# The down product of eleven row pairs as seven block products, in two parts between the column blocks of the next pair

## The chip, the cores and the metric

The kernel runs on the 8 cores of one Trainium2 chip. Each core has five engines that work in parallel, each on its own list of instructions, in order: TensorE (PE in the profile, its weight loads PEld), VectorE (DVE), ScalarE (ACT), GpSimd (POOL) and SyncE (SP, which here only starts transfers). They wait for each other on semaphores. Every core computes one of eight sequences of 4096 rows with the same program. The metric is the device time in microseconds (us) of the slowest core. Matmuls write PSUM, which has eight banks of 128 x 512 float32 here; everything else lives in SBUF, 128 partitions wide.

## The reference

For each of 8 sequences (4096 rows of 1024) the reference computes an attention block, a layer norm, and then this feed-forward block with a second layer norm; the change touches only the feed-forward block.

```
def _weight_quant(w):
    scale = 1.0 / jnp.clip(jnp.mean(jnp.abs(w)), 1e-05)
    wq = jnp.clip(jnp.round(w * scale), -1.0, 1.0) / scale
def _act_quant(x):
    scale = 127.0 / jnp.clip(jnp.max(jnp.abs(x), axis=-1, keepdims=True), 1e-05)
    xq = jnp.clip(jnp.round(x * scale), -128.0, 127.0) / scale
def _bitlinear(x, w):
    return jnp.einsum('bsi,oi->bso', _act_quant(x), _weight_quant(w))
gate = jax.nn.silu(_bitlinear(x, w_gate))
up = _bitlinear(x, w_up)
y = _bitlinear(gate * up, w_down)
x = _layernorm(x + y, axis=-1)
```

The weights become -1, 0 or 1 and the activations whole numbers up to 127. Sums and differences of a few of either are still small whole numbers, which fp16 (activations) and fp8 (weights) hold exactly. That is why products of sums can stand in for products of the blocks, with no rounding.

## The kernel before

The attention block takes the first 730 us or so and isn't touched. After it the rows are worked off in 16 pairs of 128-row chunks; n is the pair whose gate and up products are computed, m = n - 1 the pair whose down product is computed beside it, k = 0 or 1 the chunk in a pair.

**A pair on TensorE.** The inner width of 4096 is cut into 8 column blocks p of 512. From pair 2 on, the gate and up products of both chunks are computed for each p as seven products instead of eight (`p1` to `p7`, lines 840 to 871), each of 4 matmuls, in the order p1(p), p5(p), p4(p-1), p6(p), p2(p), p3(p-1), p7(p). The sums of activations they need are `xS1`, `xS2` and `xS4` (`x_sums`, line 1106, VectorE); the sums of weights are `wT2`, `wT3` and `wT4`, made once. After the eight blocks comes `down(m, n)` (line 902): 128 matmuls that multiply the previous pair's hidden rows `hqT` with the down weights, in four banks. The last two gate and up products, p4(n, 7) and p3(n, 7), sit behind its first matmuls. The last pair has `down_last`.

**Banks.** Two sets of four banks, a, c, b, e, alternate from block to block (`SETS[(p + n) % 2]`). In a block, ScalarE copies the bank a to b after p1 (`copy_b`), copies e away after p5 (`copy_q`), and applies silu to a (`silu0`) and b (`silu1`). VectorE forms c (`add_c`) between p6 and p7, updates ht1 (`add_d`) after p7, and multiplies up into gate (`mul0`) after p3. GpSimd multiplies for chunk 1 (`mul1`). TensorE waits for `copy_b` before p6, for `add_c` before p7 and for `add_d` before p4.

**Quantising a pair.** VectorE takes maxima over 1024 columns (`h_max`, j = 0 to 3 for each chunk), makes a scale (`h_scales`), ScalarE scales and rounds 1024 columns each (`h_scale`), VectorE turns them to fp16 (`h_round`, into one of four buffers `hq`), and SyncE starts a transposing transfer (`h_T`) into `hqT`. All eight pieces are done while `down(m, n)` runs. Then VectorE adds the result to the residual (`residual`, 4 operations of 512 columns), and `stats` and `normalise` finish the rows, which `y_store` writes out.

**Transfers.** The down weights lie in HBM as fp8 (`w8_hbm`) and come through four ring buffers of 512 KB, eight loads for a pair (`ring_load`). SyncE's list is one queue: a transfer that waits for its semaphore holds up all behind it. In a pair it has two transposes of the next input (`x_T`), the eight ring loads and eight `h_T`, two loads of the next rows (`load`), two stores and two residual loads (`r2_load`).

Of the kernel before, what the change touches and what calls it, by code (L numbers as in the profile page):

```python
# [126 lines left out]


def build_program():
# [22 lines left out]
    with ExitStack() as st:
# [121 lines left out]
        gsc = [hq[i].ap().bitcast(F32) for i in range(2)]  # L274
# [1353 lines left out]
```

## Time and profile before

| | us |
|---|---|
| median of 3 runs | 1968.74 (1967.72 to 1969.67) |
| profiled execution, its time | 1970.73 |
| its span on the slowest core (core 5) | 1969.2 |
| spans of the 8 cores | 1948.4 to 1969.2 |
| TensorE busy in the span | 1876.2 (95%) |
| VectorE busy | 1210.5 (61%) |
| ScalarE busy | 946.9 (48%) |
| GpSimd busy | 383.2 (19%) |

The span runs from the first to the last instruction of the slowest core. A busy share is an average over the whole span. A matmul of 512 columns is shown 0.38 us long, but the next starts before it has ended, so what a product costs is read from the distance between starts. In square brackets behind a row of the timeline stands how long the engine had been idle and what ended that.

### The profile page before, as it was taken

The numbers are of one execution on the slowest core, as the hardware profiler recorded it, in microseconds if no ns is written. First come the engines' busy times: TensorE is split into PE (matmuls) and PEld (weight loads), VectorE is DVE, ScalarE is ACT, GpSimd is POOL, SyncE is SP. The second block draws the span as 40 slices with busy tenths as digits, with TensorE's granted clock in tenths as the row PEclk, the third lists the DMA queues.
The fourth block names the chain that finished last, engine by engine and source line by source line (L and its number), as shares of the span: only waits on it lengthen the run. The fifth ranks groups of instructions, "written<-read, shape, count | busy, mean of one in ns | idle before, by whom it ended". The sixth has DMA issues, their size and how long they took to land.

```text
span 1969.2 us, 40446 instructions; the slowest of 8 cores (1948.4 to 1969.2 us)
## 1 busy us (share of the span) xinstructions
PE 1876.2 (95%) x14882; PEld 1026.5 (52%) x14882; DVE 1210.5 (61%) x1836; ACT 946.9 (48%) x1261; POOL 383.2 (19%) x476
## 2 busy tenths in 40 slices
PE   4898999999999788999999999999999999999997
PEld 4666777777776533444444444444444444444443
DVE  0364656787878667975655655656556556556553
ACT  1475677677676533333444444435344434444340
POOL 2011112243221173311211211111111112112110
PEclk9999999999999899999999999999999999999998
DMA  9979898788877625166266374473562653653645
GB/s 144 231 199 275 248 283 251 231 255 258 226 208 178 181 64 134 48 166 131 89 161 136 100 166 109 127 161 102 145 150 87 169 132 85 161 134 106 152 93 167
DMA packets 260193, 317.38 MB, mean 161 GB/s; under 512 B 176928, under 2 KB 201632, under 8 KB 255904
## 3 DMA queue, kind: packets, MB, share of 16 engines
q1 hardware_dynamic: 210720, 193.14, 37.8%
q0 software_dynamic: 49280, 121.65, 24.7%
q8 instruction: 123, 2.02, 0.4%
q14 instruction: 70, 0.57, 0.1%
HBM read 251.82 MB, written 37.75 MB: 147 GB/s over the span
## 4 chain that ended last, share of the span: by engine, by line
PE 88%; DMA 6%; DVE 2%; issue 2%; ACT 1%; POOL 1%; SPq 0%; DVEq 0%; POOLq 0%; ACTq 0%
PE pb L827 24%; PE pb L919 15%; PE pb L643 11%; PE pS L827 7%; PE pb L656 5%; PE pb L757 4%; PE pb L767 3%; PE pD L919 3%; PE pS L919 3%; PE pD L827 2%; DMA wk_sb<-wk 2%; PE pb L690 2%; PE pb L886 1%; DMA xTb<-xT 1%; PE pb L733 1%
## 5 line engine op out<-in xcount | busy, mean ns | idle before, releaser
L919 PE MATMUL pb<-ring,hqT 128*128 128x512 fp8e4 x1408 | 390.9, 379 | 0.0
L577 POOL TENSOR_TENSOR ht<-ht,hq 128x512 f32<-128x512 f32 x112 | 141.7, 1265 | 476.9 <-ACT hq L1480 476.9
L827 PE MATMUL pb<-wgs,xA 128*128 128x512 fp8e4 x896 | 229.9, 379 | 0.0
L919 PEld LDWEIGHTS pb<-ring,hqT 128*128 128x128 f16 x1408 | 137.8, 98 | 166.7 <-issue 3.1
L1501 ACT ACTIVATE ht<-ht,cons,qm 128x1024 f32<-128x1024 f32 x128 | 148.7, 1231 | 95.8 <-DVE qm L1198 89.3
L1143 DVE TENSOR_TENSOR ht<-pb,ht 128x512 f32<-128x512 f32 x128 | 88.4, 691 | 148.5 <-ACT ht L1461 98.1
L827 PE MATMUL pb<-wus,xS 128*128 128x512 fp8e4 x672 | 172.4, 379 | 0.0
L1461 ACT ACTIVATE ht<-pb,cons,xsc 128x512 f32<-128x512 f32 x128 | 99.7, 779 | 145.3 <-PE pb L827 103.0
L643 PE MATMUL pb<-xTb,wq_sb 128*128 128x128 bf16 x2048 | 127.6, 226 | 37.7 <-DMA wq_sb<-wq 23.7
L1206 DVE TENSOR_SCALAR hq<-ht 128x1024 f16<-128x1024 f32 x128 | 87.3, 693 | 120.9 <-DMA hqT<-hq 88.3
L1178 DVE TENSOR_REDUCE amp<-ht 128x1 f32<-128x1024 f32 x128 | 154.9, 1210 | 2.1 <-issue 0.2
L643 PEld LDWEIGHTS pb<-xTb,wq_sb 128*128 128x128 bf16 x2048 | 122.2, 102 | 41.1 <-issue 38.3
L827 PEld LDWEIGHTS pb<-wgs,xA 128*128 128x128 f16 x896 | 87.7, 98 | 105.7
L643 PE MATMUL pb<-xTb,wk_sb 128*128 128x128 bf16 x2048 | 120.2, 219 | 2.2 <-DMA wk_sb<-wk 1.5
L1068 DVE TENSOR_TENSOR x_c<-x_c,pb 128x512 f32<-128x512 f32 x64 | 43.5, 687 | 121.0 <-PE pb L757 121.0
L656 PE MATMUL pb<-wv_sb,xTb 128*128 128x512 bf16 x512 | 117.6, 383 | 0.0
L643 PEld LDWEIGHTS pb<-xTb,wk_sb 128*128 128x128 bf16 x2048 | 114.6, 98 | 5.7 <-issue 2.6
L1060 DVE TENSOR_TENSOR bts<-pb,trium_sb 128x512 bf16<-128x512 f32 x128 | 79.5, 684 | 61.0 <-PE pb L690 61.0
L827 PE MATMUL pS<-wT,xA 128*128 128x512 fp8e4 x448 | 114.9, 379 | 1.6 <-DVE pb L1158 0.5
L827 PE MATMUL pb<-wT,xA 128*128 128x512 fp8e4 x448 | 114.9, 379 | 1.6 <-DVE pb L1158 0.4
L757 PE MATMUL pb<-wo_sb,oT 128*128 128x512 bf16 x512 | 115.7, 379 | 0.0
L1488 ACT COPY pb<-pb 128x512 f32<-128x512 f32 x56 | 32.0, 571 | 160.4 <-PE pb L827 160.4
(180 smaller groups left out, 3091.8 us busy)
## 6 DMA issues: line engine op xcount, KB each, us to landing
ring<-w_hbm SPq DMA_DIRECT2D x128, 512.0 KB, 4.6
x_c<-x SPq DMA_DIRECT2D x32, 512.0 KB, 8.5
s_hbm<-x_c SPq DMA_DIRECT2D x32, 512.0 KB, 6.2
s1x<-s_hbm SPq DMA_DIRECT2D x32, 512.0 KB, 3.7
r2t<-s_hbm SPq DMA_DIRECT2D x32, 512.0 KB, 5.6
y<-r2t SPq DMA_DIRECT2D x32, 512.0 KB, 2.7
wgs<-wg POOLq DMA_DIRECT2D x12, 1024.0 KB, 27.0
p0in<-wu POOLq DMA_DIRECT2D x24, 512.0 KB, 7.4
```

What stands on the lines that cost most here:

```text
L577: eng.tensor_tensor(hsl, hsl, gsc[p % 2], ALU.mult).then_inc(p_m1, 1)
L643: mm = eng.matmul(b[:, pp * 128:(pp + 1) * 128], w_sb[:, ic * D + p * 128:ic * D + (p + 1) * 128], xTb[c // 2 % 2][:, ic * 256 + xo:ic * 2 ...
L656: mm = eng.matmul(b[:], xTb[c // 2 % 2][:, ic * 256 + xo:ic * 256 + xo + 128], wv_sb[:, ic * D + r * 512:ic * D + r * 512 + 512], start=(i ...
L757: mm = eng.matmul(b[:], oT[:, p * 128:(p + 1) * 128], wo_sb[:, p * D + r * 512:p * D + r * 512 + 512], start=(p == 0), stop=(p == 7))
L827: mm = eng.matmul(bank[:], xo[:, x0 + ic * 128:x0 + (ic + 1) * 128], wsb[:, w0 + ic * step:w0 + ic * step + 512], start=first and ic == 0, ...
L919: mm = eng.matmul(bk[r][:], hqT[k][:, kt * 128:(kt + 1) * 128], ring[l % 4][:, wo_:wo_ + 512], start=(kt == 0), stop=(kt == 31))
L1060: eng.tensor_tensor(dst[:, g * 512:(g + 1) * 512], pb[BANK[kind, c, g]][:], trium[:], ALU.mult).then_inc(out_sem, 1)
L1143: eng.tensor_tensor(hsl, up[:], hsl, ALU.mult).then_inc(v_m0, 1)
L1178: eng.reduce_max(amp[:, 4 * k + j:4 * k + j + 1], ht[k][:, j * 1024:(j + 1) * 1024], axis=AX.X, apply_absolute_value=True).then_inc(v_am, 1)
L1206: eng.tensor_scalar(hq[g % 4][:], ht[k][:, j * 1024:(j + 1) * 1024], -MAGIC, None, ALU.add).then_inc(v_q2, 1)
L1461: eng.activation(ht[0][:, p * 512:(p + 1) * 512], gate[:], AF.Silu, bias=CZERO, scale=xsc[:, 2 * (c % 4):2 * (c % 4) + 1]).then_inc(s_g0, 1)
L1501: eng.activation(hsl, hsl, AF.Identity, bias=CMAGIC, scale=qm[:, k:k + 1]).then_inc(s_q1, 1)
```

## The change

The down product of pair m is cut into two parts, by halves of the inner width: part 0 (j = 0, 1) is done between column blocks 3 and 4 of pair n, part 1 (j = 2, 3) behind block 7. Each part adds its share to the residual on its own. So the pieces of pair m are now quantised one by one during blocks 0 to 3 of pair n, and only the pieces j = 0 right behind the block 7 that makes them.

For m = 4 to 14 a part is seven products of 8 matmuls (`down_seven`, and `down_seven_end` for the last one, a few products later) instead of 64 matmuls. They need:

- two of four sums of activations before the part (`y_sums_1`) and two in it (`y_sum_2`, `y_sum_4`), on VectorE, 1024 columns of fp16 each, in `yS` and in place in `hqT`
- two copies between banks in the part (`copy_ya`, `copy_yc`), on ScalarE
- six additions to the residual for each part (`y_add_e`, `_a`, `_d`, `_c`, `_b`), 12 for a pair where 4 were
- seven ring loads for each part, some of them of sums of weights from a second area `wt_hbm`
- that area, filled by GpSimd (`y_blocks`, 16 times: a load of 256 KB, four operations of 512 columns of fp8, a store): three times before pair 2, then between its `mul1` of pairs 2, 3 and 4

For room in SBUF, `hq` has two buffers instead of four, and `gsc` (silu of chunk 1) one of its own instead of two. The bank sets go by `set_of(p)`: 0, 1, 0, 1, 1, 0, 1, 0 for p = 0 to 7, and part 0 uses set 0, part 1 set 1.

```
+def y_is_seven(m):
+    return MW <= m < NP - 1          # MW = 4, NP = 16
...
+def set_of(p):
+    return p % 2 if p < 4 else (p + 1) % 2
...
 def h_T(n, k, j):
-    g = place(n, k, j)
-    e.wait_ge(v_q2, g + 1)
+    e.wait_ge(v_q2, place(n, k, j) + 1)
     if n >= 1:
-        e.wait_ge(t_dr, 8 * (n - 1) + 2 * j + 2)
+        e.wait_ge(t_dr, YFIRST[n - 1 + j // 2, (j // 2 + 1) % 2])
...
+def y_blocks(g):
+    e.wait_ge(d_to, 16 * g)
+    eng.dma_start(out=y_in, in_=y_tile(w8_hbm, g)).then_inc(d_ti, 16)
...
+    eng.dma_start(out=y_tile(wt_hbm, g), in_=y_in).then_inc(d_to, 16)
...
+def down_seven(m, part, n, p):
+    z = 2 * (m - MW) + part
...
+    y_product(m, part, 0, bk["a"], hT(0, j), True)
+    p4(n, p)
+    e.wait_ge(v_yS, 4 * z + 1)
+    y_product(m, part, 1, bk["e"], yS, True)
+    p3(n, p)
+    e.wait_ge(s_ya, z + 1)
+    y_product(m, part, 2, bk["a"], hT(0, j + 1), False)
+    e.wait_ge(v_yS, 4 * z + 3)
+    y_product(m, part, 3, bk["b"], yS, False)
+    if p == 3:
+        p1(n, 4)
+    elif n + 1 < NP:
+        p1(n + 1, 0)
+    e.wait_ge(s_yc, z + 1)
+    y_product(m, part, 4, bk["b"], hT(1, j), False)
+    e.wait_ge(v_yS, 4 * z + 4)
+    y_product(m, part, 5, bk["c"], hT(0, j + 1), False)
+def down_seven_end(m, part):
+    e.wait_ge(v_dn, DNFIRST[m, part] + 4 - part)
+    y_product(m, part, 6, SETS[part]["b"], hT(1, 2 * part + 1), False)
...
 def h_round(n, k, j):
     g = place(n, k, j)
     e.wait_ge(s_q1, g + 1)
-    if g >= 4:
-        e.wait_ge(d_hT[(g - 4) % 8], 16 * ((g - 4) // 8 + 1))
-    eng.tensor_scalar(hq[g % 4][:], ht[k][:, j * 1024:(j + 1) * 1024], -MAGIC, None,
+    if g >= 2:
+        n2, k2, j2 = piece_at(g - 2)
+        e.wait_ge(d_hT[2 * j2 + k2], 16 * (n2 + 1))
+    eng.tensor_scalar(hq[g % 2][:], ht[k][:, j * 1024:(j + 1) * 1024], -MAGIC, None,
...
+            for p in range(8):
+                if p in (1, 2, 3):
+                    h_round(m, 1, p)
+                    h_round(m, 0, p)
...
+            if seven:
+                y_sum_2(m, 1)
+            h_max(n, 1, 3)
```

**VectorE behind block 7 of a pair.** In the lists below `amp` is written by `h_max`, `hsc` and `qm` by `h_scales`, `hq` by `h_round`, `xS` by `x_sums`. The first row of each list is `mul0(n, 7)`. Before:

```order
L1322 TENSOR_TENSOR ht0<-pb3,ht0 128x512 [waits s_g0,t_u0]
L1178 TENSOR_REDUCE amp<-ht0 128x1 [waits v_m0]
L1187 TENSOR_REDUCE hsc<-amp 128x1 [waits v_am]
L1189 TENSOR_SCALAR hsc<-hsc,xsc 128x1 [waits v_hs]
L1192 TENSOR_SCALAR hsc<-hsc,mean 128x1 [waits v_hs]
L1194 RECIPROCAL hsc<-hsc 128x1
L1198 TENSOR_SCALAR qm<-hsc,xsc 128x1 [waits v_hs]
L1178 TENSOR_REDUCE amp<-ht1 128x1 [waits p_m1]
```

Now, in the same place of a pair with seven products (L1459 is `y_sum_2`, whose `v_yS` product 3 waits for):

```order
L1322 TENSOR_TENSOR ht0<-pb2,ht0 128x512 [waits s_g0,t_u0]
L1359 TENSOR_REDUCE amp<-ht0 128x1 [waits v_m0]
L1459 TENSOR_TENSOR yS<-yS,hqT0 128x1024 [waits t_dr,v_yS]
L1359 TENSOR_REDUCE amp<-ht1 128x1 [waits p_m1]
L1368 TENSOR_REDUCE hsc<-amp 128x1 [waits v_am]
L1370 TENSOR_SCALAR hsc<-hsc,xsc 128x1 [waits v_hs]
L1373 TENSOR_SCALAR hsc<-hsc,mean 128x1 [waits v_hs]
L1375 RECIPROCAL hsc<-hsc 128x1
L1379 TENSOR_SCALAR qm<-hsc,xsc 128x1 [waits v_hs]
```

The sum stands behind `mul0(n, 7)` and a maximum, and the last maximum of chunk 1 now comes before the scales.

**ScalarE in the same place.** L1795 is `copy_ya`, L1774 `silu1(n, 7)`, L1808 `h_scale`, L1802 `copy_yc`, L1782 `copy_b(n + 1, 0)`, L1788 `copy_q(n + 1, 0)`:

```order
L1795 COPY pS<-pb1 128x512 [waits t_dr]
L1774 ACTIVATE gsc<-pb4,cons,xsc 128x512 [waits t_g1,p_m1]
L1808 ACTIVATE ht1<-ht1,cons,qm 128x1024 [waits v_hs]
L1802 COPY pb3<-pS 128x512 [waits t_dr,v_m0]
L1782 COPY pb4<-pb0 128x512 [waits t_p1]
L1808 ACTIVATE ht0<-ht0,cons,qm 128x1024 [waits v_hs]
L1788 COPY ht1<-pb5 128x512 [waits t_p5,v_q2]
```

Before, the eight `h_scale` of a pair stood together behind `silu1(n, 7)`. Now one stands between `copy_ya` and `copy_yc` and one between `copy_b` and `copy_q`; the other six follow in blocks 0 to 2.

**SyncE.** Before, in a pair (ring loads and the transposes of `h_T`, two by two):

```order
L377 DMA_TRANSPOSE xA0<-xq0 128x8x128 [waits t_g0]
L377 DMA_TRANSPOSE xA1<-xq1 128x8x128 [waits v_xq,t_g1]
L386 DMA ring0<-w8_hbm 128x4096 [waits t_dr]
L386 DMA ring1<-w8_hbm 128x4096 [waits t_dr]
L401 DMA_TRANSPOSE hqT0<-hq0 128x8x128 [waits v_q2]
L401 DMA_TRANSPOSE hqT1<-hq1 128x8x128 [waits v_q2]
```

Now, from the transposes of the pieces j = 1 to those of j = 2:

```order
L449 DMA_TRANSPOSE hqT1<-hq0 128x8x128 [waits v_q2]
L449 DMA_TRANSPOSE hqT0<-hq1 128x8x128 [waits v_q2]
L435 DMA ring1<-wt_hbm 128x4096 [waits t_dr]
L435 DMA ring2<-w8_hbm 128x4096 [waits t_dr]
L435 DMA ring3<-wt_hbm 128x4096 [waits t_dr]
L409 DMA s1x<-s1_hbm 128x1024
L455 DMA y<-r2t0 128x1024 [waits v_y]
L455 DMA y<-r2t1 128x1024 [waits v_y]
L449 DMA_TRANSPOSE hqT1<-hq0 128x8x128 [waits v_q2]
L449 DMA_TRANSPOSE hqT0<-hq1 128x8x128 [waits v_q2]
```

Six transfers of 512 KB have moved between the second and the third pair of transposes.

## Rows read from the trace of the kernel before

**Rows 1.** The page's busy table, TensorE.

```profile
PE 1876.2 (95%) x14882; PEld 1026.5 (52%) x14882; DVE 1210.5 (61%) x1836; ACT 946.9 (48%) x1261; POOL 383.2 (19%) x476
```

**Rows 2.** Timeline of TensorE, pairs 14 and 15: start, length, line, operation, count.

```profile
1819.77 1.03 PE L919 MATMUL pb<-ring,hqT 128*128 128x512 fp8e4 x4
...
1823.46 26.06 PE L919 MATMUL pb<-ring,hqT 128*128 128x512 fp8e4 x120
1849.36 1.03 PE L827 MATMUL pb<-wgs,xA 128*128 128x512 fp8e4 x4
...
1853.18 1.02 PE L827 MATMUL pS<-wT,xA 128*128 128x512 fp8e4 x4
...
1895.48 1.03 PE L827 MATMUL pb<-wT,xA 128*128 128x512 fp8e4 x4
1896.34 0.38 PE L919 MATMUL pb<-ring,hqT 128*128 128x512 fp8e4 x1
```

**Rows 3.** Timeline of VectorE in the same stretch.

```profile
1849.70 2.73 DVE L1216 SCALAR_TENSOR_TENSOR r2t<-pb,hsc,r2t 128x512 f32<-128x512 f32 x4 [6.04 <-PE pb L919]
1852.35 0.69 DVE L1158 TENSOR_TENSOR pb<-pS,ht 128x512 f32<-128x512 f32 x1
...
1854.52 0.67 DVE L1166 TENSOR_TENSOR ht<-pS,ht 128x512 f32<-128x512 f32 x1
...
1867.01 1.21 DVE L1178 TENSOR_REDUCE amp<-ht 128x1 f32<-128x1024 f32 x1
1868.13 0.80 DVE L1233 TENSOR_SCALAR r2t<-r2t,bnmvb,rstd 128x1024 f32<-128x1024 f32 x1
...
1896.61 0.69 DVE L1166 TENSOR_TENSOR ht<-pb,ht 128x512 f32<-128x512 f32 x1 [0.17 <-PE pb L827]
...
1900.31 0.69 DVE L1143 TENSOR_TENSOR ht<-pb,ht 128x512 f32<-128x512 f32 x1 [1.88 <-PE pb L827]
1901.10 1.22 DVE L1178 TENSOR_REDUCE amp<-ht 128x1 f32<-128x1024 f32 x1
```

**Rows 4.** Timeline of ScalarE in the same stretch.

```profile
1829.57 8.05 ACT L1501 ACTIVATE ht<-ht,cons,qm 128x1024 f32<-128x1024 f32 x7 [1.18 <-DVE qm L1198]
1850.48 0.57 ACT L1488 COPY pS<-pb 128x512 f32<-128x512 f32 x1 [12.87 <-PE pb L827]
...
1903.72 1.24 ACT L1501 ACTIVATE ht<-ht,cons,qm 128x1024 f32<-128x1024 f32 x1 [4.31 <-DVE qm L1198]
```

**Rows 5.** VectorE's groups from 900 to 1900 us: busy us, mean ns.

```profile
L1113 DVE TENSOR_TENSOR xA<-xA 128x512 f16<-128x512 f16 x13 | 5.4, 418 | 0.0
```

**Rows 6.** Transfers: issues by line, median us to landing.

```profile
ring<-w_hbm SPq DMA_DIRECT2D x128, 512.0 KB, 4.6
...
hqT<-hq SPq DMA_TRANSPOSE x128, 5.3
xA<-xq SPq DMA_TRANSPOSE x32, 3.1
```

**Rows 7.** Windows: each engine's busy us, granted clock, DMA share, GB/s.

```profile
1819.00:1822.00 3.00, 2.92 (x15) 1.15 (x14) 2.51 (x3) 0.09 (x1) 0.00 (x0) 1.00 0.47 93
1869.00:1875.00 6.00, 6.00 (x30) 2.70 (x29) 3.21 (x4) 2.72 (x4) 1.26 (x1) 1.00 0.76 262
```

**Rows 8.** Timeline of SyncE: issues in the second of those windows.

```profile
1869.01 0.34 SPq L408 DMA_DIRECT2D y<-r2t x1
1869.44 2.87 SPq L393 DMA_DIRECT2D r2t<-s_hbm x2
```

**Rows 9.** GpSimd's groups over the span: busy us, mean ns, idle before.

```profile
L548 POOL TENSOR_TENSOR wT<-wus 128x1024 fp8e4<-128x1024 fp8e4 x16 | 32.9, 2083 | 7.4 <-ACT wus L1421 7.4
```

**Rows 10.** TensorE's timeline in the last down product.

```profile
1945.37 13.93 PE L886 MATMUL pb<-ring,hqT 128*128 128x512 fp8e4 x56 [3.73 <-DMA ring<-w_hbm]
```

**Rows 11.** Windows right behind that wait, columns as in rows 7.

```profile
1944.00:1947.00 3.00, 1.63 (x5) 0.62 (x6) 0.00 (x0) 0.00 (x0) 0.00 (x0) 0.75 0.84 335
1947.00:1950.00 3.00, 3.00 (x11) 1.22 (x10) 0.91 (x2) 0.00 (x0) 0.00 (x0) 0.69 0.11 46
```

More of the change, by code:

```diff
@@ L27 @@
 NPL = 2
+MW = 4
 class Lane:
@@ L273, in build_program, with hT @@
         r2t = [E2(nc.sbuf_tensor(f"r2t{i}", [C, D], F32)) for i in range(2)]
[L274 removed]
+        def hT(k, j):
+            return hqT[k][:, j * 1024:(j + 1) * 1024]
         ones = p0lo.ap().bitcast(F32)[:, 0:128]
@@ L434, in sync @@
             attention_done(e)
-            for l in range(4):
-                ring_load(l)
+            for i in range(4):
+                ring_load(0, 0, i)
             for k in range(2):
@@ new lines, in y_block @@
+            def y_block(m, part, i, bk, late, begin, end, then=()):
+                w = y_piece(m, part, i)
+                j = 2 * part + i % 2
+                for t in range(8):
+                    for k in range(2):
+                        if i >= 2 and k == 0:
+                            e.wait_ge(v_m0, late + 1)
+                        e.wait_ge(d_hT[2 * j + k], 16 * (m + 1))
+                        mm = eng.matmul(bk["abce"[2 * (i // 2) + k]][:],
+                                        hT(k, j)[:, t * 128:(t + 1) * 128],
+                                        w[:, t * 512:(t + 1) * 512],
+                                        start=begin and i % 2 == 0 and t == 0,
+                                        stop=end and i % 2 == 1 and t == 7,
+                                        skip_group_check=True)
+                    if t == 7:
+                        mm.then_inc(t_dr, 1)
+                    if t == 1:
+                        for f in then:
+                            f()
@@ new lines, in down_last @@
+                        for half in range(2):
+                            j = 2 + half
+                            e.wait_ge(d_hT[2 * j + k], 16 * (m + 1))
+                            for t in range(8):
+                                mm = eng.matmul(bk["abce"[2 * dh + k]][:],
+                                                hT(k, j)[:, t * 128:(t + 1) * 128],
+                                                ws[2 * dh + half][:, t * 512:(t + 1) * 512],
+                                                start=False, stop=half == 1 and t == 7,
+                                                skip_group_check=True)
@@ L1381, in vector @@
+            if y_is_seven(NP - 2):
+                y_add_b(NP - 2, 1)
+            for j in range(1, 4):
+                for k in (1, 0):
+                    h_round(NP - 1, k, j)
             for k in range(2):
```

583 lines of the change are left out of this document (391 added, 192 removed).

## The prediction

> **What bounds the kernel now.** I read the busy table first: TensorE works 95% of the span and VectorE 61% [rows 1]. Then TensorE's timeline. The 120 matmuls of a down product start over 25.90 us, so one costs 0.2158 us, a product of 4 costs 0.86 and one of 8 costs 1.73 [rows 2]. From one down product to the next are 76.57 us; 352 matmuls are 75.96. A pair thus loses only 0.61 us, for example 0.37 between the end of a down product and the first p7 (3.82 us for four products that need 3.45) [rows 2]. So matmuls taken away are worth their full time, if nothing else becomes late. That decides the case, so the rest is about hand-overs.
>
> I take these from the rows. VectorE or ScalarE starts 0.27 us after the end of a product's slot (p7 starts at 1895.48, `add_d` at 1896.61) [rows 2, 3]. TensorE starts 0.14 us after VectorE (`add_c` ends 1853.04, p7 starts 1853.18); I use 0.15. VectorE's next start comes 0.6 us after one of 0.69 us and 1.12 us after a maximum. From `mul0` to the maximum that needs it are 0.79 us, and from that maximum's start over a scale to ScalarE's start are 2.62 us (1901.10 to 1903.72) [rows 3, 4]. ScalarE's `h_scale` takes 1.14 us each in a row, a copy 0.57 [rows 4].
>
> **What is removed.** 11 pairs x 16 matmuls x 0.2158 = 38.0 us.
>
> **Part 1, behind block 7.** Let T = 0 be the start of product 0. Product 0 ends at 1.73, p4 at 2.59, product 1 at 4.32, p3 at 5.18, product 2 at 6.91. Product 3 needs `y_sum_2`. VectorE reaches it late: `mul0(n, 7)` must wait for p3 and starts at 5.45, the maximum at 6.24, the sum at 7.36. How long the sum takes no row shows. The same operation at 512 columns takes 0.42 [rows 5]; bounds are 0.42 and twice that, 0.84. Fp32 work grows by 0.52 us for 512 more columns (0.69 to 1.21) [rows 3]; fp16 saves about half of that, so I take 0.69. The sum ends at 8.05, product 3 starts at 8.20 instead of 6.91: 1.29 us lost. Then the second chain: VectorE starts the last maximum at 7.96, so ScalarE starts `h_scale` at 10.58, `copy_yc` behind it at 11.72, and that ends at 12.29. Product 4 starts at 12.44. Without this it would start at 8.20 + 1.73 + 0.86 = 10.79: 1.65 lost. Together 2.94 us a pair, for 10 pairs 29.4 (the eleventh is in the tail below). `y_sum_4`, behind `x_sums`, ends at 13.7, in time for product 5 at 14.17.
>
> **Small waits.** In part 0 the chains are shorter, since `y_sum_2` stands ahead of `mul0`. I get 0.13 for `copy_yc`, 0.26 at p7(4), 0.24 at p4(5) (a maximum and an addition ahead of `add_d`), 0.27 at p7(6) (`x_scales` and two sums ahead of `add_c`), and 0.43 at p4(0), where `y_add_b` lies between `add_c` and `add_d`, which before were 2.17 us apart [rows 3] and are now 3.03. That is 1.33 a pair. Of the old 0.61 about 0.36 goes, as longer products cover it. Net 1.0 x 11 = 11 us, between 0 and 20.
>
> **The transposes for blocks 1 to 3.** `hq` now has two buffers, so `h_round(0, 3)` waits until the transpose of piece (0, 2) has landed, and VectorE holds `add_c(3)` behind it. Before, such waits lay under a down product. Follow it from T = 0: product 5 ends at 15.9, p5, product 6, p6 and p2 end at 20.2, p7(0) starts at 20.47. `add_d(0)` starts at 22.65, `h_round(1, 1)` ends at 23.9, and SyncE issues its transpose at 24.0. From there to the transpose of (0, 2) ten transfers stand in the queue: four transposes and six of 512 KB. The DMA share says what each costs: one transpose 0.47 x 3 = 1.41 us, and a store and two loads of 512 KB 0.76 x 6 = 4.56, or 1.52 each [rows 7, 8]. A transpose alone lands after 3.1 us [rows 6], 1.7 more than its work. So (0, 2) lands at 24.0 + 1.7 + 4 x 1.41 + 6 x 1.52 = 40.5. VectorE then needs 0.6 + 0.6 + 0.6 (round, two sums) + 0.69 + 0.15 until p7(3) may start: 43.1. TensorE would be there at 20.47 + 0.43 + 3 blocks of 28 matmuls (18.13) = 39.0. The wait is 4.0 us. Lower end: if the transposes went straight through, (0, 2) would land 3.1 us after an issue at 32.9, at 36.0, and cost nothing. Upper end: with the median landing of 5.3 [rows 6], 2.2 us more, 6.2. I take 4.0, because the share rows count the work itself. The Trainium skill, page "DMA: Bandwidth & Descriptors", section "Two DMAs through the same engine are not ordered", says that descriptors of one queue start in order; by that rule the ten do stack up. This gives 10 pairs x 4.0 = 40. For the first pairs, without the two sums, it is 2.4, three times, and 3.6 once: 11. Together 51 us, 0 to 80.
>
> **Pairs 2 to 4, still plain.** Behind part 1 ScalarE's `h_scale(0, 0)` stands after `copy_b` of the next pair, which waits for p1. With part 1 ending at T = 15.54, `copy_b` starts at 16.67, `h_scale` ends at 18.4, `h_round` at 19.2, four additions of 0.66 each (2.73 for four) [rows 3] follow, and `add_c` ends at 22.4. p7 starts at 22.55 instead of 19.1: 3.4 us, where 0.4 were. Three times: 9 us, and 1 for small waits.
>
> **GpSimd's sums of weights.** An fp8 operation of 1024 columns takes 2.08 us [rows 9]; at 512 I take half, four are 4.2. With its load (3 to 5 us) and its store a block takes 9 to 14 us. Two column blocks are 12.1 us, and `silu1`, which now waits for GpSimd's `mul1`, has the 14 us of a down part to catch up. I take 2 us, 0 to 30: above 12 us a block it holds TensorE up.
>
> **The tail.** Before, from the last down product (1896.34) to the end of the last matmul (1945.37 + 13.93 = 1959.30) [rows 2, 10] are 62.96 us for 264 matmuls (57.0): 6.0 of waits. Now pair 15 is quantised under 17 us of work instead of 28. From T = 0 of its part 1: product 6 ends at 17.6, the first transposes of pair 15 land at 20.3 (wait 2.8), the second ring piece behind them at 26.5 (wait 2.6), and the last four pieces must all be there before the second half: the fourth is issued when the first half ends at 36.9 and lands 4.1 us later. 192 matmuls (41.4) end at 54.8: 13.4 of waits, 7.4 more.
>
> **Sum.** -38.0 + 29.4 + 11 + 51 + 10 + 2 + 7.4 = +72.8 us on the profiled execution's 1970.7, so 2043.5. The median of the runs shown is 2.0 lower: 2041.
>
> **Rivals.**
> 1. The transposes land in time. Ring loads are asked for early and DMA is idle for much of the pair, which speaks for it; that all ten are issued within 9 us, and `hq` has two buffers, speaks against it. Then the 51 fall away: 1990.
> 2. The saving comes through. If VectorE's and ScalarE's chains in part 1 fit between the products, 38 us are gained less the tail's 7 and a few: about 1945. It needs waits of less than 3.45 us a pair in all. For it: VectorE is busy only 61%. Against: `mul0` can't start before p3 whatever the rest does, and 1.9 us of VectorE's work lie between it and the end of the sum, while product 2 gives cover of 1.7.
> 3. TensorE's clock falls in the waits at p7(3). In the last down product it stood still 3.73 us [rows 10], and the granted clock behind it was 0.75 and 0.69 for 3 us each, against 1.00 before [rows 11]. That lost 0.25 x 3 + 0.31 x 3 = 1.7 us. With it at the 11 waits of about the same length (4.0 and 3.6): 19 us more, 2060. The three waits of 2.4 us I leave out, as no row here shows the clock behind one like them. The Trainium skill, page "TensorE: Matmul & The Clock Gate", section "Why this matters for your kernels", warns of idle gaps between bursts of matmuls, behind which the engine is back at half clock; by that rule this would be the outcome in each of the 11.
>
> **How the numbers follow.** Forecast 0.50 (2041, own range 2010 to 2062); rival 1 0.24 (1990, 1972 to 2010); rival 3 0.14 (2060, up to 2080); rival 2 0.12. The range of 8 in 10 leaves out most of rival 2 and the top of rival 3: 1972 to 2072. A change under 0.2% (4 us) can't be told from none. Faster comes from rival 2 alone, 0.12; the same from between it and rival 1, 0.04; slower 0.84.
>
> **What would show each step.** In the profile after: 112 matmuls for a down product of pairs 4 to 14, and TensorE's busy time lower though the span is longer. In a pair with seven products, p3 to product 3 of part 1 apart by 3.0 us instead of 1.7 (wait on VectorE's sum), and product 4 waiting for ScalarE's copy by 1.7. At p7(3) a wait of about 4 us on `add_c`, with VectorE's `h_round` waiting for a transfer just ahead. At the first p7 behind a plain part 1, 3.4. If the last two are missing, it is rival 1; if the granted clock in a steady pair is under 1.00, rival 3. The prediction is wrong as a whole if a pair from pair 6 on takes less than 76.6 us; the sum has it at 81.0 (336 matmuls, 72.5, and 8.5 of waits).

## The result and the profile after

| | before | after |
|---|---|---|
| median, us | 1969.2 (4 runs, same chip) | 2133.54 (4 runs, 2112.39 to 2201.47) |
| ratio | 1 | 1.0735 (95%: 1.0713 to 1.0757) |
| span of the profiled execution's slowest core, us | 1969.2 | 2114.7 |
| mean granted clock, by core | 0.984 to 0.992 | 0.961 to 0.976 |

The medians hold some executions in which one die ran at a lower clock; the ratios leave these out, so I go by ratios, and where I turn one into microseconds, 0.001 is 2 us. By the ratio the changed kernel takes about 2114 us: 145 us more than before, twice the 73 that were forecast.

The page's busy table of after, which answers to [rows 1], and its chain:

```profile
PE 1891.8 (89%) x14706; PEld 1011.6 (48%) x14706; DVE 1345.8 (64%) x2024; ACT 964.0 (46%) x1305; POOL 498.7 (24%) x572
PE 66%; DMA 12%; DVE 10%; issue 6%; SPq 3%; ACT 2%; POOL 2%; DVEq 0%; POOLq 0%; ACTq 0%
```

The 176 matmuls are gone (14882 to 14706), yet TensorE is busy 16 us longer. Fewer matmuls that take more time are slower matmuls, so the clock is a suspect from the first row on. The waits of TensorE from 870 to 1930 us say where the rest is (total us, times, longest). Before, the same view has two rows of 0.5 and 0.4 us:

```profile
PE pS L931 <- DVE pb L1339: 63.3, 33, 5.0
PE pS L1055 <- ACT pb L1802: 13.9, 9, 1.9
PE pS L1055 <- DVE yS L1459: 11.4, 9, 1.3
PE pb L931 <- DVE pb L1339: 10.6, 4, 3.4
PE pb L1002 <- ACT gsc L1774: 4.1, 3, 1.9
```

L1339 is `add_c`, which p7 needs; L1802 is `copy_yc`; L1459 is `y_sum_2`. So the largest group is where the transposes were expected to bite. TensorE's timeline at p7(3) of a steady pair (start, length, line, operation, count, wait and releaser):

```profile
1485.34 1.60 PE L931 MATMUL pS<-wT,xA 128*128 128x512 fp8e4 x4 [4.46 <-DVE pb L1339]
1486.74 3.04 PE L1055 MATMUL pb<-ring,hqT 128*128 128x512 fp8e4 x8
1489.62 1.03 PE L931 MATMUL pS<-wT,xA 128*128 128x512 fp8e4 x4
```

And two windows there (length and busy us of TensorE, granted clock, DMA share, GB/s), to set beside [rows 11]:

```profile
1485.00:1488.00 3.00, 2.66 (x7) 0.61 0.97 175
1488.00:1491.00 3.00, 3.00 (x13) 0.82 0.87 269
```

The four matmuls of p7(3) take 1.40 us to the next start where 0.86 is normal, the eight behind them 2.88 where 1.73 is. The wait of 4.46 costs another 1.7. (A wait in brackets counts from the shown end of the matmul before, which lies 0.16 us behind the end of its slot. By starts, in which the forecast counts, each wait is 0.16 longer.) The timeline of VectorE ahead of that wait, and of SyncE's queue in the same stretch:

```profile
1475.81 0.69 DVE L1347 TENSOR_TENSOR ht<-pb,ht 128x512 f32<-128x512 f32 x1 [0.17 <-PE pb L931]
1481.84 0.69 DVE L1388 TENSOR_SCALAR hq<-ht 128x1024 f16<-128x1024 f32 x1 [5.33 <-DMA hqT<-hq]
...
1484.51 0.69 DVE L1339 TENSOR_TENSOR pb<-pS,ht 128x512 f32<-128x512 f32 x1
...
1469.65 0.52 SPq L409 DMA_DIRECT2D s1x<-s_hbm  x1
1470.56 2.86 SPq L455 DMA_DIRECT2D y<-r2t  x2
1473.51 11.66 SPq L449 DMA_TRANSPOSE hqT<-hq  x4
1485.26 1.08 SPq L442 DMA_DIRECT2D r2t<-s_hbm  x2
```

The rounding at 1481.84 waits 5.33 us for a transpose, with `add_c` behind it. Stores and loads have got slower in the crowd: `y<-r2t` takes 7.7 us from issue to landing in the median where it took 2.7, `s1x<-s_hbm` 7.1 where it took 3.7.

From the p7(3) of pair 6 to that of pair 15 (1231.66 to 1995.80) a steady pair takes 84.90 us, against 76.57 before [rows 2] and 81.0 forecast. Pairs 3 to 6 take 89.55, 88.29, 90.88 and 85.95, where the forecast's terms add up to about 82 each. They lie between these two p7(3), of pair 2 and of pair 6:

```profile
876.99 1.02 PE L931 MATMUL pS<-wT,xA 128*128 128x512 fp8e4 x4 [3.33 <-DVE pb L1339]
...
1231.66 1.02 PE L931 MATMUL pS<-wT,xA 128*128 128x512 fp8e4 x4 [3.86 <-DVE pb L1339]
```

### The profile page after: what moved, and what is told of

Its sections match the earlier page's. It is cut to its first block, busy times and chain, and to the rows that moved or that the text cites. A ratio compares the mean times of both kernels' runs of the same rounds, so it can differ in the third digit from the quotient of the medians.

```text
span 2114.7 us, 41122 instructions; the slowest of 8 cores (2080.8 to 2114.7 us)
## 1 busy us (share of the span) xinstructions
PE 1891.8 (89%) x14706; PEld 1011.6 (48%) x14706; DVE 1345.8 (64%) x2024; ACT 964.0 (46%) x1305; POOL 498.7 (24%) x572
## 4 chain that ended last, share of the span: by engine, by line
PE 66%; DMA 12%; DVE 10%; issue 6%; SPq 3%; ACT 2%; POOL 2%; DVEq 0%; POOLq 0%; ACTq 0%
PE pb L931 13%; PE pb L747 10%; PE pb L1055 9%; PE pS L931 5%; DMA hqT<-hq 5%; PE pb L760 5%; PE pb L861 4%; PE pb L1002 3%; PE pb L871 3%; SPq L449 2%; DMA wk_sb<-wk 2%; PE pS L1055 2%; PE pb L794 1%; DMA yS<-w_hbm 1%; PE pD L931 1%
## 5 line engine op out<-in xcount | busy, mean ns | idle before, releaser
L678 POOL TENSOR_TENSOR ht<-ht,gsc 128x512 f32<-128x512 f32 x112 | 142.4, 1271 | 606.5 <-ACT gsc L1774 606.2
L1808 ACT ACTIVATE ht<-ht,cons,qm 128x1024 f32<-128x1024 f32 x128 | 157.2, 1236 | 118.7 <-DVE hsc L1368 97.8
L931 PE MATMUL pS<-wT,xA 128*128 128x512 fp8e4 x448 | 124.5, 403 | 69.7 <-DVE pb L1339 68.4
L1055 PE MATMUL pb<-ring,hqT 128*128 128x512 fp8e4 x704 | 179.7, 404 | 1.4 <-ACT pb L1802 0.4
L747 PEld LDWEIGHTS pb<-xTb,wq_sb 128*128 128x128 bf16 x2048 | 120.2, 101 | 39.9 <-issue 37.2
L1002 PE MATMUL pb<-ring,hqT 128*128 128x512 fp8e4 x416 | 123.4, 396 | 9.3 <-DMA ring<-w_hbm 5.2
L1055 PEld LDWEIGHTS pb<-ring,hqT 128*128 128x128 f16 x704 | 71.8, 103 | 99.4 <-issue 28.9
```

Of the source, the lines that this page charges most:

```text
L678: eng.tensor_tensor(hsl, hsl, gsc[:], ALU.mult).then_inc(p_m1, 1)
L747: mm = eng.matmul(b[:, pp * 128:(pp + 1) * 128], w_sb[:, ic * D + p * 128:ic * D + (p + 1) * 128], xTb[c // 2 % 2][:, ic * 256 + xo:ic * 2 ...
L931: mm = eng.matmul(bank[:], xo[:, x0 + ic * 128:x0 + (ic + 1) * 128], wsb[:, w0 + ic * step:w0 + ic * step + 512], start=first and ic == 0, ...
L1002: mm = eng.matmul(bk["abce"[2 * (i // 2) + k]][:], hT(k, j)[:, t * 128:(t + 1) * 128], w[:, t * 512:(t + 1) * 512], start=begin and i % 2 ...
L1055: mm = eng.matmul(bank[:], lhs[:, t * 128:(t + 1) * 128], w[:, t * 512:(t + 1) * 512], start=first and t == 0, stop=t == 7, skip_group_che ...
L1808: eng.activation(hsl, hsl, AF.Identity, bias=CMAGIC, scale=qm[:, k:k + 1]).then_inc(s_q1, 1)
```

## The experiments

Two theories to start with. **Queue:** the loss is what the forecast names, transposes late in one queue and two chains in part 1, each a bit larger. **Everything else:** the parts and the new order bring waits that the forecast missed, and the clock falls in them. The first four kernels separate these.

**e1 and e2, one cause each; e3, both.**

```
e1:  SyncE, pair n        h_T(n, ., 0)  ring(n,0,0)  h_T(n, ., 1)
   +                      h_T(n, ., 2)
                          ring(n,0,1..3)  load s1x  y_store x2
   -                      h_T(n, ., 2)
                          h_T(n, ., 3)  r2_load x2  ring(n,0,4..6) ...
e2:  VectorE, end of part 1: y_sum_2 ahead of mul0(n,7), y_sum_4 and y_add_e ahead of the last maximum
     ScalarE: copy_yc ahead of h_scale(n,1,0)
```

> Only SyncE's list changes: the two transposes of pieces j = 2 stand ahead of the three ring loads, the load of the next rows and the two stores; those of j = 3 stay behind them. Theory (queue): of a steady pair's 84.9 us about 6.3 are the wait at p7(3) (4.6) and the half clock behind it (1.7). With the transposes ahead both vanish: pair about 78.6 us, granted clock 1.00 in it, the whole about 2114 - 13 x 6.3 = 2032 us. Rival (volume): the pair is long because each moves 3 MB more and VectorE does more; then the order of the queue is worth under 10 us in all.

> Only part 1's hand-overs change: VectorE does y_sum_2 ahead of mul0(n, 7), y_sum_4 and y_add_e ahead of the last maximum, and ScalarE copies copy_yc ahead of h_scale. Theory (chains): the waits at products 3 and 4 (1.4 + 1.7 us in a pair) go; about 1.2 us come back at product 6, since y_add_d now stands behind x_sums. Net about 1.7 to 2 us a pair, 2114 - 20 = 2094 us. Rival (slack): the wait at p7(3) is set by transfers, so what part 1 gives is only waited for there, and the total stays within 5 us of 2114.

> Both edits together. Theory (queue and chains are separate costs): their gains add up, about 2114 - 82 - 20 = 2012 us, pair about 76.8. Rival: they share a cause, and together they give no more than the larger alone.

Measured: e1 1.0669 (1.0638 to 1.0701), 13 us less than after; e2 1.0663 (1.0641 to 1.0684), 14 less; e3 1.0573 (1.0542 to 1.0605), 32 less. The gains add up, but e1 brings a sixth of the 82 us that the queue theory says, and e3 stays 70 us above its own 2012. Its trace shows why. Timeline of TensorE and SyncE of e1:

```profile
1399.80 1.03 PE L933 MATMUL pb<-wgs,xA 128*128 128x512 fp8e4 x4
1403.35 3.94 PE L1057 MATMUL pb<-ring,hqT 128*128 128x512 fp8e4 x10 [2.52 <-DMA ring<-wt_hbm]
...
1385.85 1.05 SPq L455 DMA_DIRECT2D y<-r2t  x2
1387.00 9.42 SPq L449 DMA_TRANSPOSE hqT<-hq  x2
1396.51 1.01 SPq L442 DMA_DIRECT2D r2t<-s_hbm  x2
1397.60 0.39 SPq L435 DMA_DIRECT2D ring<-wt_hbm  x1
```

p7(3) no longer waits, but the product with index 4 now does, for its weights, and a pair still takes about 83 us. The load of these weights stands behind two transposes, whose issue holds the queue 9.42 us, and behind two loads. The wait was handed on, not removed.

**e4, the parts without the seven products** (`MW = NP - 1`, no `y_blocks`: four blocks a part in every pair).

> No pair is done as seven products and GpSimd makes no sums of weights; left are the two parts, the pieces quantised in blocks 0 to 3, two hq buffers and the new orders. Theory (the new order is what costs): 14 pairs with a wait of 3.5 at p7(0), about 2 to 5 at p7(3) and the half clock behind them, some 83 us a pair where before had 76.6: about 2060 us. Rival (the seven products and their sums cost): without them the total is within 15 us of before, about 1975.

1.0686 (1.0653 to 1.0720), only 10 us less than after. So the two parts, the new order and two `hq` buffers cost 135 us by themselves, which the rival put at 1975 and the theory at 2060. The timeline of TensorE of e4 at the start of a pair, and of another pair at the same place:

```profile
1190.92 1.03 PE L926 MATMUL pb<-wgs,xA 128*128 128x512 fp8e4 x4
1195.32 1.87 PE L926 MATMUL pb<-wT,xA 128*128 128x512 fp8e4 x4 [3.38 <-DVE pb L1334]
1196.98 1.91 PE L926 MATMUL pb<-wgs,xA 128*128 128x512 fp8e4 x4
...
1448.26 1.02 PE L926 MATMUL pb<-wT,xA 128*128 128x512 fp8e4 x4 [3.38 <-DVE pb L1334]
1449.12 1.03 PE L926 MATMUL pb<-wgs,xA 128*128 128x512 fp8e4 x4
```

The windows ahead of the first wait and behind it, and behind the second:

```profile
1189.00:1192.00 3.00, 2.94 (x14) 1.00 0.16 30
...
1195.00:1198.00 3.00, 2.68 (x7) 0.50 0.64 173
1198.00:1201.00 3.00, 3.00 (x9) 0.50 0.41 78
...
1448.00:1451.00 3.00, 2.74 (x13) 1.00 0.40 143
```

This is the p7(0) wait that the forecast has at 3.4, but here in all 13 pairs. Behind the first one the matmuls take 0.43 us each instead of 0.216: the lower of the two clock levels, 1.2 GHz. It costs another 2.8. Behind the second, just as long, they run at full speed. By the starts, the matmuls behind the 13 waits lose 2.8 us once, 1.4 to 1.7 seven times and nothing five times, 14 us in all. The Trainium skill, page "TensorE: Matmul & The Clock Gate", section "Why this matters for your kernels", warns of idle gaps between bursts in this way. The trace agrees in eight cases of 13, with 0.50 granted behind the first wait, and in the other five it does not.

**e5 and e6, on e4: ScalarE's order, or the buffers.** e5 puts `h_scale(n,0,0)` right behind `h_scale(n,1,0)`; e6 has three `hq` buffers.

```
e5:                 h_scale(n, 1, 0)
   +                h_scale(n, 0, 0)
        ...  copy_b(n+1, 0)
   -         h_scale(n, 0, 0)
e6:  hq = 3 buffers, place(n,k,j) % 3, round g waits for the transpose of piece g - 3
```

> The kernel of e4 (two parts and the new order, no seven products; 2110.2 us, 13 waits of 3.4 us at p7(0), behind each of which the next 14 matmul slots take twice their 0.216 us, another 3.0 us), with ScalarE's h_scale(n,0,0) moved from behind copy_b(n+1,0) to right behind h_scale(n,1,0). Theory (order of ScalarE makes the wait, and the wait makes the low clock): the p7(0) wait falls to under 0.3 us and the slow matmuls behind it go as well, 13 x (3.4 + 3.0) = 83 us, 2027 us; half of that may come back as a longer p7(3) wait, 2050. Rival (the low clock is not tied to this wait): only 13 x 3.4 = 44 us, 2066. Rival (DVE's four y sums ahead of add_c take the place of the wait): 2100 or more.

> The kernel of e4 with three hq buffers instead of two (yS, unused there, makes room). Theory A (the queue's order makes the transposes of j=2 and 3 late, behind the y stores; the number of buffers matters for one rounding only): the p7(3) waits of 1.1 to 5.5 us shrink by at most 1.5 us each, 2095 to 2110. Rival (two buffers are the cause of the p7(3) wait): it goes, with the low clock behind it, 13 x (3.5 + 2) = 70 us, 2040.

e5: 1.0507 (1.0469 to 1.0545), 35 us less than e4. The p7(0) wait is gone: TensorE runs from 1191 to 1199 us without a break and at full speed, which the total alone, close to the rival's 2066, would not tell. p7(3) waits 1.9 to 4.9 us now, mostly with the low clock behind, as these windows show after a wait of 4.45:

```profile
1366.00:1369.00 3.00, 2.37 (x6) 0.50 1.01 184
1369.00:1372.00 3.00, 3.00 (x8) 0.50 0.88 323
```

The theory's 83 us were too many to begin with: it put 3.0 of low clock behind each of e4's waits, 39 us, where the trace of e4 has 14. Of the 58 that this leaves, 35 arrive; the p7(3) waits are longer than in e4 (46.1 us in all from 870 to 1930 us, against 39.9), with more low clock behind them. e6: 1.0592 (1.0559 to 1.0625), 18 us less than e4, between its two theories. Buffers and ScalarE's order each count; neither is the cause alone.

**e7 and e8.** e7 is e3 with ring loads 1 to 3 ahead of the transposes and stores behind all of them. e8 is after without GpSimd's weight sums.

> The kernel of e3 (both fixes, 2084.6 us; a wait of 3 to 5 us for the ring load of product 3 in every pair from 5 on, with 1.3 to 3.3 us of half speed behind it), with the loads ring(n,0,1..3) issued before all eight transposes, and s1x load and y stores behind the transposes. Theory: the ring wait goes and no transpose gets late enough to be waited for at p7(3): 10 x (4.0 + 2.0) = 60 us less, 2025. Rival (SyncE's queue is simply too full in this stretch, the wait moves on to the transposes, the y stores or ring loads 4 to 6): 2070 to 2100.

> The kernel after without GpSimd's sums of weight blocks (both calls of y_blocks left out); the seven products read the plain weights in their place, so that part of the computation is left out. Theory (the blocks hold up mul1 and with it silu1 of pairs 2 to 4 only): pairs 2 to 4 take 85 instead of 88 to 91 us, 12 to 15 us less, about 2100. Rival (they cost nothing, pairs 2 to 4 are slow for their own reasons): 2114. Rival (they also load the transfers of the later pairs): below 2090.

e7: 1.0631 (1.0590 to 1.0673), no faster than e3; its theory (2025) fell, and the time is in the rival's range. The wait for product 4's weights stayed (what the text calls the ring load of product 3 is that of index 4), since that load still stood behind the r2t loads, which wait for the stores to land. e8: 1.0717 (1.0677 to 1.0757) against 1.0735, within the noise. Its trace says more. The p7(3) of pair 2 and of pair 6 in e8:

```profile
888.81 1.02 PE L925 MATMUL pS<-wT,xA 128*128 128x512 fp8e4 x4 [2.12 <-DVE pb L1333]
...
1229.05 1.87 PE L925 MATMUL pS<-wT,xA 128*128 128x512 fp8e4 x4 [5.55 <-DVE pb L1333]
```

Pairs 3 to 6 take 340.2 us here and 354.7 in after. By the cores' means it is 340.6 (7 cores) against 352.7 (6 cores). So these pairs are 12 to 14 us shorter, as the theory says. The total hides it, since in e8's profiled execution the attention block, which no edit touches, ends 7.6 us later (mean of the cores).

**e9, stores and r2t loads on GpSimd's queue** (on e3; `y_store` behind `mul1(n,1)`, `r2_load` behind `mul1(n,2)`). **e10, with all else that was found; e11, the same without the seven products.**

```
e10: e9, and  h_scale as in e5;  y_sums_1(m,1) behind mul0(n,5), not ahead of add_c(n,6);
     p5(n,4) between products 3 and 4 of part 0;  last pair: ring loads ahead of transposes
e11: e10 with MW = NP - 1, no y_blocks
```

> The kernel of e3 (both fixes, 2084.6 us) with the y stores and r2t loads of all pairs but the last store issued by GpSimd instead of SyncE (behind mul1(n,1) and mul1(n,2)). Theory (ring load 4 of part 0 is late because SyncE stands behind the r2t loads, which wait for the y stores to land): its wait of 3 to 5 us goes, with 1.3 to 3.3 us of half speed behind it, 11 x (3.8 + 2.2) = 66 us, 2020; the four transposes ahead of it may leave a third, 2040. Rival (the transfer itself is slow in this stretch, whichever queue the stores are in): 2075 or more.

> The kernel of e9 with the rest of what was found: h_scale(n,0,0) right behind h_scale(n,1,0); the sums of part 1 behind mul0(n,5) instead of ahead of add_c(n,6); p5(n,4) between products 3 and 4 of part 0; in the last pair ring loads ahead of transposes and stores. Theory (each wait of after has its own cause, and a wait of 3.4 us costs about 3 more in clock): against e9 3 x 6.4 for p7(0) of pairs 2 to 4, 11 x 1.1 for p7(6), 11 x 0.8 for product 4, 12 in the tail = 52 us, 1968 with e9 at 2020, about the time of the kernel before. Rival (the waits come back elsewhere, as between after and e3): no more than 25 us less than e9.

> The kernel of e10 with four blocks a part in every pair (no seven products, no weight sums, no y sums). Theory (176 matmuls of 0.216 us are 38 us; seven products cost their small waits of about 1 us a part and copies, so some 12 us net is left): 1980, 12 to 25 us slower than e10. Rival (the products' waits eat the saving, as e4 beside after suggests): equal to e10 within 8 us or faster.

e9 has no ratio; its profiled execution took 2097.4 us, where e3's took 2084.5, so no gain (a miss of 60 to 80). e10: 1.0523 (1.0490 to 1.0557), about 25 us less than e9, which is all that its rival allows; its theory had 1968. e11: 1.0140 (1.0105 to 1.0175). In e11 nearly every wait is gone, at two parts, two buffers and four blocks. So of e4's 135 us all but 28 were the order of the work and of the queues. But now the seven products cost 75 us over e11, where their matmuls should save 38. The theory had them gain 12 to 25; the rival, that their waits eat the saving, is right and goes far beyond the break-even that it names. Timeline of VectorE and SyncE of e10 in a steady pair:

```profile
1473.36 1.22 DVE L1287 TENSOR_REDUCE xsc<-s1x 128x1 f32<-128x1024 f32 x1 [4.63 <-DMA s1x<-s_hbm]
...
1476.58 0.68 DVE L1481 TENSOR_TENSOR yS<-yS,hqT 128x1024 f16<-128x1024 f16 x1
...
1462.25 0.43 SPq L409 DMA_DIRECT2D s1x<-s_hbm  x1
1463.36 9.76 SPq L449 DMA_TRANSPOSE hqT<-hq  x2
```

The load of `s1x` is issued at 1462.25 and its reader starts at 1473.36, 11 us later. Just ahead of the load stand four transposes and three ring loads, just behind it two transposes, and GpSimd's transfers run beside them. `y_sum_2` stands behind it on VectorE, and product 3 behind that (a wait of 2.75). The same stands in e9, 6.78 us long. It had been hidden under longer waits for as long as those were there.

**e12 and e13, the s1x load moved; e15, GpSimd's blocks whole again.**

```
e12: SyncE: load s1x right behind x_T(2n+3);  h_T(n, ., 3) behind ring(n,0,4..6)
     GpSimd: y_blocks split, load behind one mul1, sums and store behind the next
     VectorE: y_add_d ahead of y_add_a;  last pair: each ring piece awaited where it is used
e13: e12 without the seven products        e15: e12 with whole blocks, five a pair
```

> The kernel of e10 (2072.1 us), changed where its trace still shows waits. The load of s1x is issued right behind x_T(2n+3) instead of behind six ring loads and six transposes (in e10 it landed 11 us after its issue, VectorE's x_scales waited 4.6 us for it and product 3 of part 0 3.0 us for VectorE); the transposes of j = 3 stand behind ring load 6; y_add_d stands ahead of y_add_a in part 0; each GpSimd block is split, load behind one mul1 and sums behind the next; the last pair takes each ring piece where it is used. Theory (the loss of the seven products is in transfers of one stretch and in GpSimd's blocks, not in the products): 11 x (2.9 + 1.0) for product 3, 11 x 0.6 for product 6, 25 in pairs 2 to 4, 5 in the tail = 80 us, 1992. Rival (transfers of this stretch collide in any order, so the wait moves to another tile): 2045 or more.

> The kernel of e12 with four blocks a part in every pair (no seven products, weight sums or y sums). Theory: as e11 (1997.1 us), less 3 to 5 us in the tail: 1993, so that seven products are worth nothing to 5 us here. Rival (seven products come out as their 176 fewer matmuls say): 25 us and more above e12.

> The kernel of e12 with GpSimd's blocks whole again, three ahead of the loop and five a pair in pairs 2 to 4, as in after. Theory (in a pair without other waits a block holds up mul1 and with it silu1 and TensorE): back come the 11.7, 3.0, 8.5 us and the 3.7 behind each that e10 shows in pairs 2 to 4, less what e12 still waits there, 20 to 25 us: 2030. Rival (as in the kernel after, where leaving the blocks out was worth 4 us): 2012.

e12: 1.0221 (1.0154 to 1.0288); e13: 1.0116 (1.0086 to 1.0146); e15: 1.0312 (1.0265 to 1.0359). e12 takes back some 60 us of the 80 of its theory, and a pair takes 78 instead of 80.6. The wait for `s1x` is gone. But e12 makes five changes at once. The shorter pairs are some 29 of the 60 us and the split blocks about 18 (e15); what the move of `s1x` gives alone isn't shown. VectorE's waits for transfers from 1100 to 1950 us had this first row in e10, and no row for `s1x` in e12:

```profile
DVE xsc L1287 <- DMA s1x<-s_hbm: 45.6, 10, 6.8
```

The seven products still cost 21 us over e13. Whole blocks cost about 18 us more (the intervals of e15 and e12 overlap a little), much as e8's trace has it for the kernel after. TensorE in e15, at p1 of a block:

```profile
990.08 1.86 PE L951 MATMUL pb<-wgs,xA 128*128 128x512 fp8e4 x4 [9.30 <-ACT gsc L1797]
```

**e14 and e16, the chains between products, then the slow cores.**

```
e14:  p6(n, p)
   +  product 6 of the part before
      p2_(n, p)                          VectorE: y_sum_4 ahead of y_add_e
e16:  y_store, r2_load one mul1 earlier; last pair: yS and gsc as third and fourth hq
```

> The kernel of e12 (2008.7 us) with TensorE's last product of each part (index 6) behind p6 instead of ahead of it, and y_sum_4 ahead of y_add_e in part 0. Theory (each of the seven products' waits is a chain of one result to the next, and work put between takes it away): per steady pair 1.3 and 1.1 for product 6 less 0.2, and 0.9 for product 5, 11 x 3.1 = 34 us, 1975, about the time of the kernel before. Rival (DVE's order hands the wait on, to add_c and p7(0)): 2000 or more.

> The kernel of e14 (1986.1 us; its cores' spans run from 1947 to 1990 us, and the slow ones show waits of 2.4 to 4.7 us for y_add_d, which waited for the r2t load on GpSimd's queue), with each y store and r2t load one mul1 earlier, and in the last pair four buffers for the rounded pieces (yS and gsc, then free, beside the two hq). Theory (the slow cores wait for r2t loads; the tail for transposes of two buffers, 3.3 and 3.2 us): 4 to 8 us in pairs 5 to 8 of the slow cores and 4 in the tail, 1975, within 1% of the kernel before and not faster. Rival (what is left is spread over cores by transfers that collide): 1986 again.

e14: 1.0094 (1.0059 to 1.0128). e16: 1.0016 (0.9983 to 1.0050), 1976.0 us median, level with before. e14 gained 25 of the 34 us that its theory gave, e16 came out as its own said (1976 against 1975). The largest waits of e16, same view and stretch as for after above:

```profile
PE pS L964 <- DVE pb L1374: 8.7, 7, 2.8
PE pb L964 <- ACT pb L1822: 4.0, 9, 0.5
PE pb L964 <- DVE ht L1382: 3.0, 11, 0.4
```

And two of its products a pair apart, on core 2, 74.97 us where before has 76.57:

```profile
1266.19 1.89 PE L1088 MATMUL pb<-ring,yS 128*128 128x512 fp8e4 x8
...
1341.16 1.89 PE L1088 MATMUL pb<-ring,yS 128*128 128x512 fp8e4 x8
```

**e17 and e18, the last two.** e17 starts the seven products at pair 5 and has no block ahead of the loop (`MW = 5`). e18 is e16 without them.

> The kernel of e16 (1976.0 us, 1.0016 of before), with the seven products from pair 5 on instead of 4 and all 16 GpSimd blocks inside pairs 2 to 5 (none ahead of the loop, where e16 still shows waits of 3.6, 3.0, 2.2 and 2.0 us at add_c and add_d). Theory (four blocks ahead of the loop hold up rsqrt2 and with it VectorE): 8 to 11 us of waits go, 1.6 us is lost for the pair that stays with four blocks: 1968, ratio 0.997 to 0.998. Rival (the waits are mul1's behind split blocks and stay): 1977.

> The kernel of e16 without the seven products (four blocks a part in every pair, no weight sums or y sums): its price by itself in the final schedule. Theory: a pair of e16 takes 75.0 us, one of e13 77.5, 11 x 2.5 = 27 us less for seven products, of which the early waits give back some 10: 1988 to 1993. Rival (e13's excess over before was in the tail that e16 mended): 1980 or less.

e17: 1.0003 (0.9978 to 1.0028). e18: 1.0078 (1.0064 to 1.0092). So in a schedule without large waits seven products are worth 12 to 15 us, and the parts that they need cost 15: no version beats the kernel before. e17's theory had 0.997 to 0.998, inside its interval; whether e17 is better than e16 the intervals don't say.

## Why the prediction was wrong

The direction, slower, was right, and so was the place of the largest wait. The time was 73 us off and outside the range. The step that failed most is the price behind a wait: the clock, which the forecast left out of its sum, cost about 33 of the 73. By its own steps:

**Removed matmuls, -38.0.** The matmuls went, but they don't all reach the end. In the best schedule, e16 against e18, 12 us arrive. A pair of e18 takes 77.47, one of e16 75.0, which is 2.5 of the 3.45 that 16 matmuls are; 11 of these are 27 us, and the first pairs and the tail give half of it back.

**Part 1, 2.94 a pair.** Right. Forecast were 1.29 for product 3 and 1.65 for product 4; the steady pairs show 1.24 to 1.33 on `y_sum_2` and 1.41 to 1.59 on `copy_yc`, about 1.4 and 1.65 by starts:

```profile
1364.42 1.89 PE L1055 MATMUL pS<-ring,yS 128*128 128x512 fp8e4 x8 [1.28 <-DVE yS L1459]
...
1368.62 1.67 PE L1055 MATMUL pS<-ring,hqT 128*128 128x512 fp8e4 x7 [1.46 <-ACT pb L1802]
```

The fp16 sum over 1024 columns, bounded between 0.42 and 0.84 and taken as 0.69, takes 0.68.

**Small waits, 1.0 a pair.** One was mis-sized: p7(6), forecast 0.27, waits 1.05, 1.2 by starts. VectorE's second sum ahead of it takes 1.75 instead of 0.68 in nine of eleven pairs, when GpSimd's `mul1` starts just before it. VectorE and GpSimd of after:

```profile
1346.66 1.75 DVE L1453 TENSOR_TENSOR hqT<-hqT 128x1024 f16<-128x1024 f16 x1
...
1346.59 1.27 POOL L678 TENSOR_TENSOR ht<-ht,gsc 128x512 f32<-128x512 f32 x1 [5.01 <-ACT gsc L1774]
```

**Transposes, 4.0 at p7(3).** The mechanism was right, the size a little short: 3.5 to 4.6 in steady pairs, 4.3 in the mean and 4.46 by starts. Ten transfers in a row was the right count, and 16.5 us for them came close: from the issue at 1465.43 to the rounding that waits for (0, 2), at 1482.69, are 17.3. The prices of 1.41 and 1.52 us for each were read from windows at DMA shares of 0.47 and 0.76 [rows 7], while here the share is 0.94 to 1.06 from 1467 to 1479 us; whether the 0.8 comes from that isn't shown.

**The clock, given 0.14 as rival 3.** This is the step that failed most. I had 1.7 us behind one wait of 3.73 [rows 10, 11], and still left it out of the sum, as a case of its own. It is no alternative to the waits but a surcharge on most long ones: 1.4 to 2.7 us behind p7(3) in after, 1.9 in the mean of pairs 6 to 14; in e4, 0 to 2.8 behind p7(0). 81.0 with 0.46 for the longer wait, 1.9 for the clock and 0.9 for p7(6) is 84.3 of the 84.9 measured. Over the kernel that is 17 us of clock in the nine steady pairs, 9 in pairs 3 to 6 and 7 in the tail.

**Pairs 2 to 4, 10 and GpSimd, 2.** The p7(0) wait of 3.4 is exact (3.38 at 1031.45), but the clock behind it was not counted: 2.9, 1.7 and 1.3 us by the starts, and 2.7 behind the p7(3) of pair 5. GpSimd was a guess of 2 with an upper bound of 30: blocks of 9 to 16 us make ScalarE wait up to 14.3 us for `mul1`'s buffer, and TensorE 1 to 2 us at three places. Together pairs 3 to 6 take 27 us more than forecast. Leaving out the blocks (e8) shortens these pairs by 12 to 14, so about half is the blocks, mis-sized at 2, and most of the rest the clock.

**The tail, 7.4.** Mis-sized. From product 0 of pair 15's part 1 (2036.32) to the end of its last matmul's slot (2107.3) are 71 us, forecast 54.8. The last two waits are 5.24 and 13.20. The first is what the forecast's 2.8 and 2.6 add up to; the second was forecast at 4.1:

```profile
2061.12 16.33 PE L1002 MATMUL pb<-ring,hqT 128*128 128x512 fp8e4 x64 [5.24 <-DMA ring<-w_hbm]
2090.64 16.92 PE L1045 MATMUL pb<-ring,hqT 128*128 128x512 fp8e4 x64 [13.20 <-DMA ring<-w_hbm]
```

I counted each ring piece from the end of the half before. But four transposes with two buffers (12.25 us of SyncE at 2063.10), two y stores and two r2t loads, which wait for the stores to land, stood ahead of the last pieces. And 64 matmuls take 16.3 and 16.9 instead of 14.0: the clock again, granted at 0.50 for the first 3 us behind each wait.

Nine steady periods at 3.9, the four pairs with 27 and the tail with 16 make 78; the profiled execution is 72.7 above the sum (2116.2 against 2043.5), so some 5 us came off elsewhere, which I haven't traced.

**The rivals.** Rivals 1 (transposes in time, 1990) and 2 (saving comes through, 1945) are refuted for this kernel by the 4.46. What rival 2 claims, waits under 3.45 a pair in all, is reached from e14 on only (e16: 75.0 us a pair), after more than ten moves, and even there the first pairs, the tail and the parts themselves eat it.

## What to carry to other kernels

When an engine that ran without gaps gets waits of 3 us and more, price each at its length plus what the clock takes behind it, here 1.3 to 2.9 us behind most and nothing behind five of the 13 in e4; that is a term of the sum, not a rival. A queue that is near its ceiling in a stretch must be priced by that stretch's landing times, and for each load moved into it the reader behind the reader must be followed: here `s1x`, VectorE, y_sum, product. And the price of one part depends on the waits around it, and a total can hide it: GpSimd's blocks looked free by e8's total, though its trace has 12 us for them, and the seven products with their blocks cost 10 us by e4, 75 by e11, and gained 12 against e18.

## What the runs showed of the hardware

- **The clock falls behind waits, not always at the same length.** Granted was 0.50 behind 3.4 us (e4) and 4.45 (e5). Of 13 waits of 3.38 us in e4, eight had the low clock behind them and five had not. Within e5, behind p7(3) waits of 3.04 us (first window) and 2.61 us (second):

```profile
1202.80:1205.80 3.00, 2.85 (x13) 1.00 1.50 138
...
1283.00:1286.00 3.00, 2.89 (x8) 0.58 1.51 150
```

  The shorter wait lost the clock, the longer kept it. In the tail of after even one of 2.36 us (product 4 at 2048.88) lost it: its eight matmuls take 3.37 us to the next start instead of 1.73. Behind the steady waits of up to 1.6 us in after the matmuls run at full speed. What decides in between these runs don't show.
- **VectorE and GpSimd exclude each other on some operations.** The fp16 sum of two SBUF tiles took 1.75 us whenever `mul1` had started 0.07 us before it, and ended 0.55 us after `mul1` did; alone it took 0.68. Once the sum started first, 0.22 us ahead (1263.16): then it took 0.69, and `mul1` 1.60 instead of 1.27. A `y_sum_2` whose partner had started 0.83 before took 0.98, a normalisation 1.25 instead of 0.80. The Trainium skill, page "SBUF — State Buffer", section "SBUF: two separate sides", says that the two engines' shared ports are an exclusive lock for a whole instruction, among others for a VectorE operation with two SBUF inputs against a GpSimd one that reads SBUF, and that the one that starts first gets it. The trace agrees: the later one is the longer one both ways round.
- **Transposes hold the queue that issues them.** Four in a row kept SyncE 11.66 us in after, two 9.42 us in e1; two in a quieter stretch of e1 take 2.62. What stands behind them is issued late, whatever its own wait.
- **A store under load.** `y<-r2t` of 512 KB landed in 2.7 us before, 7.7 after, 10.0 on GpSimd's queue in e10 and 4.9 there in e16 (medians of the page), with the same bytes each time.
